# A transformer layer on eight cores: the down stage waits for its own block of tokens, and the last output block goes in two halves

**Trace summary.** How to read it: one execution, slowest core, us unless ns; L and a number is a source line. 1 busy time by engine, 2 the same in 40 slices (tenths; PEclk the granted TensorE clock), 3 DMA queues, 4 the chain that set the end, 5 groups by cost and what they waited for, 6 DMA issues and landing times.

```text
span 859.7 us, 14073 instructions; the slowest of 8 cores (855.4 to 859.7 us)
## 1 busy us (share of the span) xinstructions
PE 811.8 (94%) x4660; PEld 348.8 (41%) x4660; DVE 364.3 (42%) x450; ACT 328.7 (38%) x388; POOL 99.6 (12%) x152
## 2 busy tenths in 40 slices
PE   7788899998999898999999999999999999999998
PEld 3333333333333333444444444444444444444443
DVE  2476666777777876744211122222222111212222
ACT  1367788888888887323111110000111111110000
POOL 8000001220330133020100000000300000000000
PEclk9799999999999999999999999999999999999999
DMA  8999923000000003037523131000662231001223
GB/s 119 159 170 206 223 94 99 2 2 2 2 1 2 1 2 50 2 49 126 79 42 48 28 49 25 1 1 1 96 100 34 40 49 27 1 0 50 98 105 141
DMA packets 25763, 49.93 MB, mean 58 GB/s; under 512 B 1760, under 2 KB 5856, under 8 KB 25696
## 3 DMA queue, kind: packets, MB, share of 16 engines
q0 software_dynamic: 17264, 32.25, 24.5%
q1 hardware_dynamic: 8432, 16.78, 5.8%
HBM read 72.88 MB, written 8.39 MB: 95 GB/s over the span
## 4 chain that ended last, share of the span: by engine, by line
PE 80%; ACT 7%; issue 6%; DVE 3%; DMA 2%; POOL 0%; ACTq 0%; DVEq 0%; POOLq 0%
PE pm L571 19%; PE ps L525 13%; PE ps L530 13%; ACT att L605 7%; PE pu L525 6%; PE pu L530 6%; PE ps L351 6%; PE pu L366 5%; PE pm L393 3%; PE pm L338 3%; PE pu L383 2%; DMA xr<-wq 2%; PE pm L254 2%; DVE xh L667 1%; PE pm L306 1%
## 5 line engine op out<-in xcount | busy, mean ns | idle before, releaser
L605 ACT ACTIVATE att<-ps 128x1024 bf16<-128x1024 f32 x256 | 246.1, 1023 | 61.4 <-PE ps L351 59.8
L571 PE MATMUL pm<-hid,att 128*128 128x512 bf16 x768 | 166.1, 379 | 2.4 <-DVE hid L860 2.4
L632 ACT ACTIVATE kva<-ps 128x512 bf16<-128x512 f32 x64 | 38.1, 597 | 249.2 <-PE ps L525 249.2
L351 PE MATMUL ps<-att,kva 64*128 64x512 bf16 x512 | 93.2, 386 | 25.7 <-ACT att L605 21.5
L571 PEld LDWEIGHTS pm<-hid,att 128*128 128x128 bf16 x768 | 75.0, 98 | 93.5 <-issue 3.4
L860 DVE SCALAR_TENSOR_TENSOR hid<-ps,kva 128x512 bf16<-128x512 f32 x64 | 44.1, 691 | 159.9 <-PE ps L530 159.9
L892 DVE TENSOR_TENSOR xr<-pm,xr 128x512 f32<-128x512 f32 x64 | 44.3, 691 | 124.3 <-PE pm L571 124.3
L366 PE MATMUL pu<-att,kvt 128*64 128x512 bf16 x512 | 77.6, 393 | 0.2 <-ACT att L605 0.2
L351 PEld LDWEIGHTS ps<-att,kva 64*128 64x128 bf16 x512 | 27.0, 93 | 101.5 <-issue 100.5
L743 DVE TENSOR_TENSOR pr<-att 128x1024 bf16<-128x1024 bf16 x65 | 50.3, 775 | 29.9 <-ACT att L605 29.0
L525 PE MATMUL ps<-xh,wgu 128*128 128x512 bf16 x256 | 60.5, 379 | 0.0
(11 more groups left out here) (99 smaller groups left out, 717.7 us busy)
## 6 DMA issues: line engine op xcount, KB each, us to landing
xr<-x SPq DMA_DIRECT2D x4, 2048.0 KB, 17.9
out<-xr SPq DMA_DIRECT2D x7, 1024.0 KB, 4.5
att<-wd POOLq DMA_DIRECT2D x24, 256.0 KB, 12.6
xh<-x POOLq DMA_DIRECT2D x4, 1024.0 KB, 26.3
xr<-wq POOLq DMA_DIRECT2D x8, 512.0 KB, 42.6
hid<-wo POOLq DMA_DIRECT2D x8, 512.0 KB, 68.4
wgu<-wg POOLq DMA_DIRECT2D x12, 256.0 KB, 4.9
wgu<-wu POOLq DMA_DIRECT2D x12, 256.0 KB, 5.6
```

The lines of the kernel that those rows point to most:

```text
L351: m = e.matmul(PS[s % 2][:, hd * 512:(hd + 1) * 512], kva[hd * 64:hd * 64 + 64, kc * 128:(kc + 1) * 128], QP[u % 2][hd * 64:hd * 64 + 64, ...
L571: m = e.matmul((M0, M1)[i % 2], WD[:, c * 1024 + o * 128:c * 1024 + (o + 1) * 128], hid_at(c, tb), start=(c == 0), stop=(c == NHALF - 1))
L605: e.activation(PT[s % NP], PS[s % 2], AF.Exp, scale=SC_ATTN).then_inc(a_exp, 1)
L632: e.activation(SILU[n % 4], GU[n % 3][0], AF.Silu, scale=INV127).then_inc(a_silu, 1)
```

**Timings so far.**

| | us |
|---|---|
| median time | 861.92 |
| lowest time | 860.19 |
| time of the profiled execution | 861.34 |
| its span, slowest core | 859.7 |
| spans of the eight cores | 855.4 to 859.7 |
| TensorE matmuls busy | 811.8 (94%) |
| VectorE busy | 364.3 (42%) |
| ScalarE busy | 328.7 (38%) |

**Reference program.**

```python
# x: 8 x 2048 x 1024, float32
x = x + attention(layernorm(x))          # 8 heads of 256, keys and values from a 64-wide latent
h = layernorm(x)
gate = h @ (w_gate / 127).T              # w_gate, w_up: 3072 x 1024 integers
up   = h @ (w_up / 127).T
x = x + (silu(gate) * up) @ (w_down / 127).T     # w_down: 1024 x 3072 integers
```

**Patch.** Ahead of each of a half's first four down groups, TensorE waits for the hidden blocks of that group's own tokens, where it waited ahead of the first group for all 48. This holds in both halves. The very last group (output block 7, token block 3 of the second half) is computed as two sums over 256 columns each, the second in the other PSUM bank; it is added in two additions and stored in two stores of 128 KB.

```diff
@@ sync: stores of the last output block
-            for tb in range(NTB):
+            for tb in range(NTB - 1):
                 e.wait_ge(v_down, NCH * NTB + NTB * o + tb + 1)
                 e.dma_start(out=out_d[o * 128:(o + 1) * 128, tb * 512:(tb + 1) * 512],
                             in_=xr_at(o, tb)).then_inc(d_out, 16)
-            e.wait_ge(d_out, 16 * (NCH - 1 + NTB))
+            for part in (0, 1):
+                e.wait_ge(v_down, 2 * NCH * NTB + part)
+                at = (NTB - 1) * 512 + part * 256
+                e.dma_start(out=out_d[o * 128:(o + 1) * 128, at:at + 256],
+                            in_=xr_at(o, NTB - 1)[:, part * 256:part * 256 + 256]).then_inc(d_out, 16)
+            e.wait_ge(d_out, 16 * (NCH + NTB))
@@ tensor
+            def last_down(o, tb):
+
+                for part in (0, 1):
+                    if part == 1:
+                        e.wait_ge(v_down, 2 * NCH * NTB - 1)
+                    for c in range(NHALF):
+                        m = e.matmul((M1, M0)[part][:, 0:256], WD[:, c * 1024 + o * 128:c * 1024 + (o + 1) * 128],
+                                     hid_at(c, tb)[:, part * 256:part * 256 + 256],
+                                     start=(c == 0), stop=(c == NHALF - 1))
+                    m.then_inc(p_down, 1)
+
@@ tensor: down stage
                     if i == 0:
-                        e.wait_ge(v_h, FFN_HALF * (half + 1))
                         e.wait_ge(v_var, 2 * NTB)
+                    if i < NTB:
+
+                        e.wait_ge(v_h, FFN_HALF * (half + 1) - NTB + 1 + tb)
                     if n >= 2:
                         e.wait_ge(v_down, n - 1)
+                    if n == 2 * NCH * NTB - 1:
+                        last_down(o, tb)
+                        continue
@@ vector: additions of the down stage
                     if half == 1:
                         e.wait_ge(v_down, i + 1)
+                    if half == 1 and i == NCH * NTB - 1:
+                        last = xr_at(o, tb)
+                        e.tensor_add(last[:, 0:256], M1[:, 0:256], last[:, 0:256]).then_inc(v_down, 1)
+                        e.wait_ge(p_down, 2 * NCH * NTB + 1)
+                        e.tensor_add(last[:, 256:512], M0[:, 0:256], last[:, 256:512]).then_inc(v_down, 1)
+                        continue
                     e.tensor_add(xr_at(o, tb), (M0, M1)[i % 2], xr_at(o, tb)).then_inc(v_down, 1)
```

**Outcome.** Run time stayed within half a per cent, down by 0.36%.

The changed kernel took 858.23 us (median of its runs) against 861.61 us for the kernel before on the same chip: a ratio of 0.9964, 95% interval 0.9952 to 0.9976, so 3.1 us off (2.1 to 4.1). The ratio leaves out one execution of each kernel in which the chip was in a slower state, at 944.21 and 967.86 us, and the medians keep it, so they stand 3.4 us apart. The profiled execution took 858.44 us with a span of 856.8 us on its slowest core. That core and the slowest core of the profile before had the same mean granted clock, 0.992, so their stretches can be laid side by side.

A forecast was written before the change was run, and what follows sets the result against it. The prediction took TensorE to bound the kernel where the change acts; 2.4 + 0.3 + 0.1 - 0.2 = 2.6 us off a middle of about 861.2 gave 858.6 us, range 856.6 to 861.0.

The forecast's parts named there:

- The seam: Between up products and down groups in both FFN halves: TensorE's idle behind VectorE's last hidden block, all 2.4 us, goes.
- That the last hidden block would be written before a group needs it: Down groups start 2.6 us apart, so the last hidden block (0.70 us) is long done when its group comes.
- The end: At the kernel's tail: 0.3 us off the last addition, 0.1 off the last store, 0.2 lost on short matmuls.
- The addition over half the columns: VectorE's last addition, on the path, falls from 0.69 us to an estimated 0.4, so 0.3 us go.
- The allowance of 0.2 us for short matmuls above their weight loads: Last group: 24 matmuls of 256 columns at 0.108 us, just above a 98 ns weight load; 0.2 us loss allowed.
- The wait for the other bank: In the split last group, this wait ends inside the first half.
- The last store: At the kernel's end, the store shrinks from 256 KB, which took 2.0 us, perhaps by 0.1 us.
- The way to a slower kernel: Last group: short matmuls don't overlap weight loads, 4.9 us instead of 2.6; extra store delays last by 1 us; 862 us.

**Why the prediction was right, and which of its terms were off.**

The prediction, 858.6 us, was right: the kernel took 858.23 us, 0.9964 of the time before (0.9952 to 0.9976), 3.1 us off where 2.6 were forecast.

**The main cause is the loosened wait.** In the kernel before, TensorE ended the up products of each half of the FFN and then stood still until VectorE had multiplied and written the last hidden block, though its first down group reads a block finished three products earlier. With the loosened wait alone, the last group left whole, the kernel took 858.97 us against 861.97, a ratio of 0.9964 (0.9952 to 0.9977): the whole gain, within the interval. With the halved last group alone it took 861.17 us, a ratio of 0.9991 (0.9982 to 1.0), and TensorE's listed idle of 2.4 us was there again.

**The seam was under-sized: 2.4 us forecast, 2.76 measured.** The prediction added up the idle that the profile lists ahead of the first down matmul, 1.2 us in each half. From matmul start to matmul start the seams shrank by 1.37 us (3.09 to 1.72) and 1.39 us (3.11 to 1.72). The difference is the overlap of matmuls in a stream: the profile gives a matmul 0.379 us, yet in a stream one starts every 0.216 us, so after a full stop the 0.163 us of overlap is lost as well, and the listed idle, which begins at the modelled end of the last matmul, leaves it out. The Trainium skill, "TensorE: Matmul & The Clock Gate", section "Step-by-step: what each phase is for", says that the drain of one matmul overlaps the fill of the next in a stream and that an isolated one can't hide it; the starts here agree, 0.216 us apart where a single matmul is given 0.379. The Trainium skill, "Perfetto Trace Analysis", section "Tensor Engine Instruction (MATMUL, LD_WEIGHTS)", adds that the profiler estimates TensorE's end times, which is why the reading above goes by starts. With 24 more such stops put into the kernel before, by a wait for the block just ahead in every second pair of gate and up products of the second half, the time rose by 27.6 us (26.2 to 29.0): the idle listed at each was 1.01 us, 24.2 us in all, and only with the lost overlap, 1.17 us from start to start, does the sum come to 28.1.

**That the last hidden block would be written before a group needs it was right, with room to spare.** The last hidden block is written by 771.32 + 0.69 = 772.01 us in the second half; the group that needs it starts three groups after 770.98, at about 770.98 + 3 x 2.59 = 778.75. In a kernel whose first three groups waited for 47 of the 48 blocks instead of their own the starts were still 1.73 us apart and the ratio was 0.9955 (0.994 to 0.997): one product of slack hides the chain through VectorE entirely.

**The end: 0.2 us forecast, 0.46 us measured on the slowest cores.** Three terms made it up, 0.3 + 0.1 - 0.2.
- The addition over half the columns was right: 0.69 became 0.42 us, 0.27 off where 0.3 was said.
- The allowance of 0.2 us for short matmuls above their weight loads was too much. The 24 matmuls of 256 columns took 2.63 us against 2.59 for 12 of 512, and the last of the two additions started 83.18 us after the half's first down matmul where the last whole one had started 83.22 us after it: weight loads of 98 ns still hid under matmuls 0.11 us apart. The wait for the other bank ended inside the first half, as forecast: the 24 matmuls ran without a listed idle.
- The last store was put at 0.1 us less. From the end of the last addition to the end of the span it went from 2.37 to 2.22 us on the two slowest cores. Over the eight cores the median went from 2.61 to 2.22 us, and over three kernels profiled with the whole store and three with the halved one, 24 cores each, from 2.57 to 2.23. So the smaller store is worth some 0.3 us on a typical core; three of the 24 still took 2.58 to 2.98 us, so one pair of cores can't settle it.

**The way to a slower kernel did not occur.** It had the short matmuls and their weight loads in series, 4.9 us instead of 2.63 measured, and the added store holding up the last one by 1 us, where from the last addition to the end most cores needed less than before.

What stays open: how much of the 3.1 us the end gives. The traces say 0.5 to 0.7 us, and the timing of the halved group alone 0.8 us with an interval that reaches 0; the loosened wait alone and the whole change came to the same ratio, so no timing shows that the end adds anything.

**What to carry to other kernels.**

Where one stage hands over to the next on an engine that should never stop, count which producer the consumer's first group really needs: a wait for all of them puts the last product, the other engine's work and the hand-over in series, and a wait one product back already hid a stop of 1.4 us here. Price such a stop from the starts of the matmuls on either side against the same distance in an unbroken stream, not from the idle column. Before a seam's price is carried to another place in the kernel, read a seam of that place.

**What the runs showed of the hardware.**

- A full stop of TensorE cost 0.16 to 0.17 us more than its listed idle, at the down groups (1.37 and 1.39 against 1.20 and 1.23 us) and at the added seams (1.17 against 1.01).
- From the end of VectorE's last hidden block to TensorE's next matmul it was 0.40 and 0.36 us ahead of the two halves' down groups and 0.15 us at an added seam.
- Matmuls of 256 columns, each with a weight load of its own of 98 ns, ran at 2.63 / 24 = 0.110 us, so halving the columns halved the time.
- From the last addition to the end, cores needed 2.34 to 3.22 us with a last store of 256 KB (24 cores in three kernels) and 2.13 to 2.98 with one of 128 KB (24 cores in three others).
